# The DMA of the turned negated maxima goes from ScalarE's queue to SyncE's, out of two slots

## The chip, the cores and the metric

The kernel runs on the 8 cores of one Trainium2 chip. The cores work on their own and exchange nothing: core c takes batch c // 4 and a quarter of that batch's tokens. The metric is the device time of the slowest core in microseconds (us).

## The reference

The reference is a transformer block on x of 2 x 1024 x 512 (float32): x + attention(layernorm(x)), then that + FFN(layernorm(of it)).

- Attention has 32 query heads and 8 key/value heads of 16 columns each, rotary embedding on q and k, a causal mask and a softmax over the keys: `attn = softmax(where(causal, q @ k.T / 4, min))`, `out = attn @ v`, then a 512 x 512 projection.
- The FFN is `(silu(x @ Wg.T) * (x @ Wu.T)) @ Wd.T` with 1376 inner columns.

## The kernel before, in words

Each core owns 256 queries (32 of each of eight 128-row tiles) and computes keys and values of all 1024 tokens of its batch. The engines run programs of their own, written out by hand, and meet only through semaphores. The order of each program is the order of the work; nothing is planned at run time.

Until about 50 us the core normalises x, projects q, k and v, applies the rotation and splits q and k into three bf16 parts. These parts go to DRAM (`store_q`, `store_k`) and come back as stacked rows (`load_q`, `load_k`), because the split products of a head are packed into one matmul with 112 contraction rows. `load_q(c)` fetches the rows of two heads with three DMAs (192, 192 and 64 KB), and `stack_queries` on VectorE puts them into `q_stack`.

Then come the eight key/value heads n = 0 to 7, each in two passes:

1. Maxima. TensorE forms scores with keys along the columns (`max_scores`, line 1237), and VectorE takes each row's masked maximum (`max_unit`, line 964). GpSimd negates the 8 maxima of each partition and splits them into three bf16 parts (`split_neg_max`), so they are a tile `neg_max` of 128 partitions x 24.
2. Exponentials. TensorE forms scores again, now with keys along the partitions (`exp_scores`, line 1264), in 11 units e = 0 to 10. Three more contraction rows, 112 to 114 of `q_stack`, carry the negated maxima, so the matmul subtracts each query's maximum. ScalarE takes the exponential of each unit (`exp_unit`, line 724), and TensorE multiplies by the values (`times_values`, line 1287). Scores pass through a ring of three PSUM banks, which TensorE fills and ScalarE empties in the order of the list `RING`.

The maxima must therefore become rows of `q_stack` before the exponentials of their head. For head 0 this is done with matmuls. For heads 1 to 7 it is done during the exponentials of the head before. After unit e = 6 of head n - 1 TensorE transposes `neg_max` (`turn`, line 1251) into the ring's next bank. ScalarE's `neg_rows(n)` copies it to `neg_max_t` (24 x 128 bf16, line 734) and issues a DMA of 6 KB (line 737) that writes rows 112 to 114 of `q_stack[n % 4]`. The semaphore `neg_in` tells its landing. TensorE waits for it ahead of e = 0 of head n (line 1260). In `neg_rows` ScalarE also waits until the DMA of the head before has landed, as `neg_max_t` is a single slot.

SyncE issues all other DMAs, in one order: `load_q(2)` after `store_q(2)` has landed, then `store_q(3)`, two loads of `wo`, `load_q(3)`, and then a loop over n = 2 to 7. There it waits for `neg_in` of head n + 1 (line 459) and then issues bulk loads for the FFN: `own` at n = 2, `wo` at n = 3 and 4, two `load_up` of 512 KB each at n = 2 to 4, and two `load_wd` of 256 KB each from n = 4 on. After the heads come the last projection, the second layernorm and the FFN over 11 tiles.

Of the kernel before, what the change touches and what calls it, by code (L numbers as in the profile page):

```python
# [20 lines left out]
ACT = mybir.ActivationFunctionType  # L21
F32 = mybir.dt.float32
F32R = mybir.dt.float32r
BF16 = mybir.dt.bfloat16

P = 128
# [5 lines left out]
ST = SEQ // P  # L32
# [9 lines left out]
PARTS = 3  # L42
TERMS = [PARTS, PARTS, 1]
STACK = sum(TERMS) * HD
STACKM = STACK + PARTS
SLOTS = 4
# [9 lines left out]
ERING = 3  # L56
# [13 lines left out]
GCOLS = GH * GR  # L70
# [39 lines left out]
RING_AT = {what: i for i, what in enumerate(RING)}  # L110
# [27 lines left out]
def build(nc, x_keys, x_own, wqkv_t, wo_t, wgu_t, wd_t, cos_t, sin_t, masks, v_rows, out):  # L138

    with ExitStack() as ctx:  # L140
        def sem(name):
            return ctx.enter_context(nc.semaphore(name))

        def sb(name, shape, dt=F32, scope=ctx):
            return scope.enter_context(nc.sbuf_tensor(name, shape, dt))
# [12 lines left out]
        ring_ps = [ps[:, 4 + s, :] for s in range(ERING)]  # L158
# [12 lines left out]
        q_stack = [sb(f"q_stack{s}", [P, COLS], BF16) for s in range(SLOTS)]  # L171
# [7 lines left out]
        maxima = sb("maxima", [P, 2, ST])  # L179
        max_rest = sb("max_rest", [P, 2, ST])  # L180
        neg_max = sb("neg_max", [P, PARTS, ST], BF16)
        neg_max_t = sb("neg_max_t", [PARTS * ST, P], BF16)
        o_vals = sb("o_vals", [P, 2, OWN])
        o_sums = sb("o_sums", [P, 2, OWN])
        sums = sb("sums", [P, OWN])
# [103 lines left out]
        neg_in = [sem(f"neg_in{s}") for s in range(SLOTS)]  # L289
# [4 lines left out]
        ring_read = sem("ring_read")  # L294
# [56 lines left out]
        def neg_count(n):  # L351

            return 16 * (n // SLOTS + (n % SLOTS > 0))

        def wait_parts(engine, r):

            by_dve = r in SOON
            engine.wait_ge(part2_done[by_dve], part2_count(r, by_dve))
# [11 lines left out]
        def _(sp):  # L370
            def load_x(t):
                sp.dma_start(x_in[:, t, :], x_keys[t * P:(t + 1) * P, :]).then_inc(x_loaded[t], 16)
# [11 lines left out]
            def load_k(late):  # L384
                heads = HEADS_LOADED[late]
                for c in range(HALVES):
                    sp.wait_ge(k_stored[c], 16)
                row = 0
                for terms in TERMS:
                    src = (k_dram.rearrange("n d r t -> (d r) n t") if terms == PARTS else  # L390
                           k_dram[:, :, 0, :].rearrange("n d t -> d n t"))[:, heads, :]
                    sp.dma_start(k_stack[row:row + terms * HD, heads, :], src).then_inc(k_in[late], 16)
                    row += terms * HD

            def store_q(c):
                wait_parts(sp, ROPE_AT["q", c])
                for m in range(PARTS):
                    sp.dma_start(q_dram[m, :, 0, :].rearrange("d (h t) -> h d t", t=OWN)[c * 2 * GH:(c + 1) * 2 * GH, :, :],  # L398
                                 q_parts[:, m, c, :]).then_inc(q_stored[c], 16)

            def load_q(c):
                sp.wait_ge(q_stored[c], 16 * PARTS)
                if c >= 2:
                    sp.wait_ge(stack_done, 2 * (c - 1) - 1)
                row, cols = 0, slice(c * 2 * COLS, (c + 1) * 2 * COLS)
                for m, terms in enumerate(TERMS):
                    sp.dma_start(q_rows[c % 2][row:row + terms * HD, :, :, :].rearrange("p n h t -> p (n h t)"),  # L407
                                 q_dram[m, :, :, cols].to_broadcast([HD, terms, 2 * COLS])).then_inc(q_in[c % 2], 16)
                    row += terms * HD

            def load_wo(k):
                if k >= 2:
                    sp.wait_ge(wo_lo_done, k - 1)
                sp.dma_start(wo_raw[:, k % 2, :], wo_t[k * P:(k + 1) * P, :]).then_inc(wo_loaded[k % 2], 16)

            def load_up(i):
                s, r = i % URAW, inter_rows(i)
                if i >= URAW:
                    sp.wait_ge(up_lo_done, i - URAW + 1)
                sp.dma_start(up_raw[:, s, :, :, 0:r].rearrange("p w k c -> p (w k) c"),  # L420
                             wgu_t[:, i * P:i * P + r].rearrange("(k p) c -> p k c", p=P)).then_inc(up_loaded[s], 16)

            def load_wd(i):
                s, r = i % DRAW, inter_rows(i)
                if i >= DRAW:
                    sp.wait_ge(wd_lo_done, i - DRAW + 1)
                sp.dma_start(wd_raw[0:r, s, :], wd_t[i * P:i * P + r, :]).then_inc(wd_loaded[s], 16)

            load_x(0)
            load_x(1)  # L430
            load_w(0)
# [13 lines left out]
            store_q(1)  # L445
            load_q(1)
            load_k(1)
            store_q(2)
            load_q(2)
            store_q(3)  # L450
            for c in range(QC):
                sp.wait_ge(q_stored[c], 16 * PARTS)
# [3 lines left out]
            load_q(3)  # L456
            for n in range(2, NKV):
                if n + 1 < NKV:
                    sp.wait_ge(neg_in[(n + 1) % SLOTS], neg_count(n + 1))
                if n == 2:  # L460
                    sp.dma_start(own[:, :, :], x_own.rearrange("(a p) n -> p a n", p=P)).then_inc(own_in, 16)
                if n in (3, 4):
                    load_wo(n - 1)
                for i in range(2 * n - 4, min(2 * n - 2, URAW)):
                    load_up(i)
                for i in range(max(2 * n - 8, 0), min(2 * n - 6, DRAW)):
                    load_wd(i)
# [181 lines left out]
        def _(act):  # L649
# [76 lines left out]

            def neg_rows(n):

                s = n % SLOTS
                i = RING_AT["turn", n, 0]  # L730
                act.wait_ge(ring_filled, i + 1)
                if n >= 2:
                    act.wait_ge(neg_in[(n - 1) % SLOTS], neg_count(n - 1))
                act.activation(neg_max_t[:, :], ring_ps[i % ERING][0:PARTS * ST, 0:P // 2].bitcast(BF16), ACT.Copy
                               ).then_inc(ring_read, 1)
                act.wait_ge(ring_read, i + 1)
                act.dma_start(q_stack[s][STACK:STACKM, :].rearrange("m (g c) -> m g c", c=GCOLS), neg_max_t[:, :]
                              ).then_inc(neg_in[s], 16)

            def copy_o(n):  # L740

# [60 lines left out]
            for what, n, e in RING:  # L802
                if what == "turn":
                    neg_rows(n)
                else:
                    if n >= 1 and e == LAST_UNIT[0] + 1:
                        copy_o(n - 1)
                    exp_unit(n, e)
                    if (n, e) in LATE_PARTS:
                        part(*LATE_PARTS[n, e])  # L810
                    if e == NU - 2 and 2 <= n < 2 + KT:
                        wo_upper(n - 2)
                    if (n, e) in DOWN_UPPER:
                        down_upper(DOWN_UPPER[n, e])
# [313 lines left out]
        def _(pe):  # L1128
# [142 lines left out]
            def times_values(n, j):  # L1271
                tiles = list(dict.fromkeys(t for t, _, _ in STEPS[j]))
                pe.wait_ge(ring_read, RING_AT["exp", n, LAST_UNIT[j]] + 1)
                if j == 0 and n == 0:
                    pe.wait_ge(v_copied, 2 * HALVES)
                    pe.wait_ge(rotated, len(ROPES))
                if j == 0 and n >= 1:
                    pe.wait_ge(o_copied, 2 * n)
                if j == 0 and n == NKV - 1:
                    pe.wait_ge(max_read, ST * NKV)  # L1280
                for t in tiles:
                    v = v_all[:, t, n // 2, 2 * (n % 2):2 * (n % 2) + 2, :].rearrange("p b d -> p (b d)")
                    for h in range(GH):
                        head = probs_of(n, j, t).rearrange("p (g h r) -> p g h r", h=GH, r=GR)[:, :, h, :]
                        rows = slice(h * 2 * HD, (h + 1) * 2 * HD)
                        if n < NKV - 1:
                            mm = pe.matmul(o_ps[rows, GR * t:].rearrange("p (g r) -> p g r", r=GR), v, head,  # L1287
                                           start=(t == 0), stop=(t == ST - 1), skip_group_check=True)
                            continue
                        for a in range(OT):  # L1290
                            g0, g1 = max(t, a * ST // OT), (a + 1) * ST // OT
                            if g0 < g1:
                                mm = pe.matmul(o_last[a][rows, GR * (g0 - a * ST // OT):].rearrange("p (g r) -> p g r", r=GR), v,  # L1293
                                               head[:, g0 - t:g1 - t, :], start=(t == 0), stop=(t == g1 - 1),
                                               skip_group_check=True)
                mm.then_inc(pv_done, 1)
# [179 lines left out]
```

## Time and profile before

| | us |
|---|---|
| three runs | 201.12, 197.96, 199.43 (median 199.43) |
| profiled execution, span of its slowest core (core 3) | 198.4 |
| spans of the eight cores | 193.3, 195.2, 198.3, 198.4, 195.9, 198.0, 193.4, 194.1 |
| TensorE busy on core 3 | 166.3 (84%) |
| VectorE | 121.4 (61%) |
| ScalarE | 103.7 (52%) |
| GpSimd | 86.2 (43%) |

The span is counted from the first to the last instruction of a core. The profile gives no other time of that execution beside its span; the span is 1.0 us below the median of the three runs and inside their range. TensorE's busy time counts matmuls whose ends are modelled, so 84% is not 84% of its peak. A share of busy time says little about one stage; which wait ends last in a stage says more.

### The profile page before, as it was taken

To read this page: it belongs to the slowest core of one execution; us is meant where nothing else is said; L and a number is where in the kernel's file an instruction comes from. 1 tells how busy PE (TensorE), PEld (TensorE's weight loads), DVE (VectorE), ACT (ScalarE), POOL (GpSimd) and SP (SyncE) were. 2 spreads that over 40 slices of the span, in tenths; PEclk is the share of its full clock that TensorE was granted. 3 is DMA by queue.
4 is the path that set the end of the run, shared out by engine and by line. 5 is a ranking of instruction groups with operands and counts; after the bars stand their busy time and mean duration, and the time that the engine had idled before them with its cause. 6 is when DMAs were issued, how large, how long until landed. Compare 5 with 4: busy or idle time off the path is not lost.

```text
span 198.4 us, 3847 instructions; the slowest of 8 cores (193.3 to 198.4 us)
## 1 busy us (share of the span) xinstructions
PE 166.3 (84%) x1388; PEld 111.7 (56%) x1388; DVE 121.4 (61%) x279; ACT 103.7 (52%) x219; POOL 86.2 (43%) x130
## 2 busy tenths in 40 slices
PE   5379986899407998959999996989679999999993
PEld 4267765586102443314344342555379999999992
DVE  2389698696714494965769956934843555664222
ACT  3389536815401687735597776665574444343121
POOL 8892579302060263462054627645000555666300
PEclk9999999999955999985999999999979999999998
DMA  5998000574880013449092950484200451000002
GB/s 126 280 288 285 2 5 0 191 147 113 158 141 1 1 43 94 116 128 297 21 241 85 241 184 3 143 229 132 85 3 0 106 134 41 0 0 2 3 0 106
DMA packets 21728, 20.71 MB, mean 104 GB/s; under 512 B 2461, under 2 KB 16285, under 8 KB 21709
## 3 DMA queue, kind: packets, MB, share of 16 engines
q1 hardware_dynamic: 21520, 20.42, 37.7%
q8 instruction: 11, 0.18, 0.4%
q10 hardware_dynamic: 189, 0.04, 0.1%
q14 instruction: 8, 0.07, 0.1%
HBM read 18.32 MB, written 2.10 MB: 103 GB/s over the span
## 4 chain that ended last, share of the span: by engine, by line
PE 55%; DMA 16%; DVE 8%; POOL 6%; issue 6%; SPq 5%; ACT 3%; ACTq 0%; POOLq 0%
PE banks L1394 17%; PE banks L1264 8%; PE banks L1406 8%; PE banks L1287 7%; PE banks L1237 7%; DMA k_stack<-k_rows_dram 6%; DMA q_stack<-neg_max_t 4%; DMA x_in<-in_x_keys 3%; DMA q_rows_dram<-q_parts 3%; PE banks L1305 2%; SPq L407 2%; DVE stats L865 2%; PE banks L1267 1%; SPq L398 1%; PE banks L1293 1%
## 5 line engine op out<-in xcount | busy, mean ns | idle before, releaser
L964 DVE CUSTOM_DVE_ANT_0 masked<-banks,mask 128x1024 bf16<-128x1024 f32 (+3 forms) x64 | 46.3, 752 | 21.6 <-PE banks L1237 21.3
L724 ACT ACTIVATE probs<-banks 128x512 f32<-128x512 f32 (+3 forms) x88 | 42.8, 524 | 31.7 <-PE banks L1267 26.3
L1264 PE MATMUL banks<-q_stack,k_stack 115*128 115x512 bf16 (+1 forms) x96 | 32.1, 350 | 4.5 <-DMA q_stack<-neg_max_t 3.0
L1237 PE MATMUL banks<-k_stack,q_stack 112*128 112x512 bf16 (+1 forms) x96 | 27.2, 354 | 10.3 <-DMA k_stack<-k_rows_dram 8.2
L1394 PE MATMUL banks<-xn_hi,up_hi 128*128 128x256 f32 (+1 forms) x88 | 25.5, 290 | 0.1
L1394 PE MATMUL banks<-xn_lo,up_hi 128*128 128x256 f32 (+1 forms) x88 | 25.4, 288 | 0.0
L1394 PE MATMUL banks<-xn_hi,up_lo 128*128 128x256 f32 (+1 forms) x88 | 25.3, 288 | 0.0
L1287 PE MATMUL banks<-probs,v_all 128*32 128x256 f32 (+7 forms) x448 | 24.7, 305 | 0.0
L584 POOL CAST wd_hi<-wd_raw 128x512 fp32r<-128x512 f32 (+1 forms) x8 | 9.7, 1211 | 29.6 <-PE banks L1406 29.6
L1264 PEld LDWEIGHTS banks<-q_stack,k_stack 115*128 115x128 bf16 x96 | 9.5, 99 | 22.1 <-ACT probs L724 9.5
L1237 PEld LDWEIGHTS banks<-k_stack,q_stack 112*128 112x128 bf16 x96 | 8.6, 104 | 19.5 <-DMA k_stack<-k_rows_dram 8.5
L1394 PEld LDWEIGHTS banks<-xn_hi,up_hi 128*128 128x128 f32 (+1 forms) x88 | 17.2, 195 | 0.9 <-issue 0.5
L1045 DVE TENSOR_TENSOR up_lo<-up_raw,up_hi 128x1024 fp32r<-128x1024 f32 (+1 forms) x11 | 14.2, 1295 | 5.3 <-ACT up_hi L756 5.2
L1394 PEld LDWEIGHTS banks<-xn_lo,up_hi 128*128 128x128 f32 (+1 forms) x88 | 17.2, 195 | 0.4
L1394 PEld LDWEIGHTS banks<-xn_hi,up_lo 128*128 128x128 f32 (+1 forms) x88 | 17.2, 195 | 0.0
L586 POOL TENSOR_TENSOR wd_lo<-wd_raw,wd_hi 128x512 fp32r<-128x512 f32 (+1 forms) x11 | 14.5, 1325 | 5.7 <-ACT wd_hi L765 5.1
L1115 DVE TENSOR_TENSOR prod<-banks,gate 128x256 f32<-128x256 f32 (+1 forms) x11 | 4.7, 424 | 19.0 <-PE banks L1394 10.2
L1287 PEld LDWEIGHTS banks<-probs,v_all 128*32 128x32 f32 x448 | 8.7, 111 | 10.8 <-issue 5.8
L1267 PE MATMUL banks<-hidden,ident 128*128 128x128 bf16 x64 | 13.7, 227 | 0.0
L756 ACT ACTIVATE up_hi<-up_raw 128x1024 fp32r<-128x1024 f32 (+1 forms) x8 | 8.3, 1038 | 8.9 <-PE banks L1394 8.9
L844 ACT ACTIVATE gate<-banks 128x256 f32<-128x256 f32 (+1 forms) x11 | 4.2, 384 | 15.5 <-PE banks L1394 15.5
L531 POOL TENSOR_TENSOR w_lo<-w_raw,w_hi 128x512 fp32r<-128x512 f32 x6 | 8.6, 1440 | 7.4 <-ACT w_hi L652 7.4
(158 smaller groups left out, 340.6 us busy)
## 6 DMA issues: line engine op xcount, KB each, us to landing
up_raw<-in_wgu_t SPq DMA_DIRECT2D x10, 512.0 KB, 6.2
wd_raw<-in_wd_t SPq DMA_DIRECT2D x10, 256.0 KB, 3.0
x_in<-in_x_keys SPq DMA_DIRECT2D x8, 256.0 KB, 6.9
q_rows<-q_rows_dram SPq DMA_DIRECT2D x8, 192.0 KB, 3.7
k_stack<-k_rows_dram SPq DMA_DIRECT2D x2, 576.0 KB, 9.4
w_raw<-in_wqkv_t SPq DMA_DIRECT2D x1, 1024.0 KB, 10.8
wo_raw<-in_wo_t SPq DMA_DIRECT2D x4, 256.0 KB, 3.8
k_rows_dram<-k_parts SPq DMA_DIRECT2D x2, 384.0 KB, 3.2
```

The costliest lines, as they stand in the source:

```text
L531: pool.tensor_tensor(w_lo[:, :, cols], w_raw[:, :, cols], w_hi[:, :, cols].bitcast(F32), ALU.subtract).then_inc(w_lo_done, 1)
L584: pool.tensor_copy(wd_hi[0:r, s, :], raw).then_inc(wd_hi_done, 1)
L586: pool.tensor_tensor(wd_lo[0:r, s, :], raw, wd_hi[0:r, s, :].bitcast(F32), ALU.subtract).then_inc(wd_lo_done, 1)
L724: act.activation(probs[:, (NS * n + j) % PRING, at:at + cols], ring_ps[i % ERING][:, 0:cols], ACT.Exp, scale=SCALE).then_inc(ring_read, 1)
L964: dve.tensor_tensor_reduce(masked[:, i % MRING, 0:w], max_ps[:, b0:b0 + w], mask[:, SEQ - w:], 1.0, NEG, ALU.add, ALU.max, maxima[:, n % 2 ...
L1045: dve.tensor_tensor(up_lo[:, s, :, :, 0:r].rearrange("p w k c -> p (w k) c"), up_raw[:, i % URAW, :, :, 0:r].rearrange("p w k c -> p (w k) ...
L1237: mm = pe.matmul(max_ps[:, b0 + k0:b0 + k1], q_stack[s][0:STACK, g * GCOLS:(g + 1) * GCOLS], k_stack[0:STACK, n, k0:k1], start=True, stop= ...
L1264: mm = pe.matmul(ring_ps[i % ERING][:, at:at + cols], k_stack[0:STACKM, n, t * P:(t + 1) * P], q_stack[s][0:STACKM, q0:q0 + cols], start=T ...
L1267: mm = pe.matmul(ring_ps[i % ERING][:, at:at + GCOLS], ident16[:, :], hidden[:, :], start=False, stop=True)
L1287: mm = pe.matmul(o_ps[rows, GR * t:].rearrange("p (g r) -> p g r", r=GR), v, head, start=(t == 0), stop=(t == ST - 1), skip_group_check=True)
L1394: mm = pe.matmul(bank[0:r, :], b[:, s, w, k, 0:r], x[:, k, :], start=(k == 0 and p == 0), stop=(k == KT - 1 and p == 2))
L1406: mm = pe.matmul(y_ps[a], h[0:r, i % 2, a * P:(a + 1) * P], w[0:r, s, :], start=False, stop=(i == IT - 1 and p == 2), skip_group_check=True)
```

## The change

`neg_max_t` gets two slots, used by even and odd n. ScalarE's `neg_rows(n)` keeps the copy and loses the DMA, and the wait for the own copy ahead of that DMA. From n = 3 on it waits for the DMA of head n - 2, where it waited for that of head n - 1 from n = 2 on. SyncE gets `move_neg(n)`: it waits until ScalarE has copied, and issues the same 6 KB DMA. It stands behind `load_k(1)` for n = 1, behind `load_q(2)` for n = 2, and at the top of the loop for n = 3 to 7; so n = 3 stands behind `load_q(3)`.

```diff
-        neg_max_t = sb("neg_max_t", [PARTS * ST, P], BF16)
+        neg_max_t = sb("neg_max_t", [PARTS * ST, 2, P], BF16)
...
+            def move_neg(n):
+
+                s = n % SLOTS
+                sp.wait_ge(ring_read, RING_AT["turn", n, 0] + 1)
+                sp.dma_start(q_stack[s][STACK:STACKM, :].rearrange("m (g c) -> m g c", c=GCOLS), neg_max_t[:, n % 2, :]
+                             ).then_inc(neg_in[s], 16)
...
             load_q(1)
             load_k(1)
+            move_neg(1)
             store_q(2)
             load_q(2)
+            move_neg(2)
             store_q(3)
...
             load_q(3)
             for n in range(2, NKV):
                 if n + 1 < NKV:
+                    move_neg(n + 1)
                     sp.wait_ge(neg_in[(n + 1) % SLOTS], neg_count(n + 1))
...
             def neg_rows(n):
 
-                s = n % SLOTS
                 i = RING_AT["turn", n, 0]
                 act.wait_ge(ring_filled, i + 1)
-                if n >= 2:
-                    act.wait_ge(neg_in[(n - 1) % SLOTS], neg_count(n - 1))
-                act.activation(neg_max_t[:, :], ring_ps[i % ERING][0:PARTS * ST, 0:P // 2].bitcast(BF16), ACT.Copy
+                if n >= 3:
+                    act.wait_ge(neg_in[(n - 2) % SLOTS], neg_count(n - 2))
+                act.activation(neg_max_t[:, n % 2, :], ring_ps[i % ERING][0:PARTS * ST, 0:P // 2].bitcast(BF16), ACT.Copy
                                ).then_inc(ring_read, 1)
-                act.wait_ge(ring_read, i + 1)
-                act.dma_start(q_stack[s][STACK:STACKM, :].rearrange("m (g c) -> m g c", c=GCOLS), neg_max_t[:, :]
-                              ).then_inc(neg_in[s], 16)
```

## Rows read from the trace of the kernel before

**Rows 1.** Spans of cores with their mean granted TensorE clock.

```profile
core 3: 198.4 us, clock 0.946
core 5: 198.0 us, clock 0.954
```

**Rows 2.** Chain that ended last, core 3: start us, us, what.

```profile
73.95 3.39 DMA q_stack<-neg_max_t
...
83.17 5.12 DMA q_stack<-neg_max_t
```

**Rows 3.** Timeline of ScalarE, core 3: start us, us, queue, line, what, [idle before, releaser].

```profile
65.58 1.21 ACTq L737 DMA_DIRECT2D q_stack<-neg_max_t  x1
...
83.17 0.73 ACTq L737 DMA_DIRECT2D q_stack<-neg_max_t  x1
...
85.00 0.49 ACT L724 ACTIVATE probs<-banks 128x384 f32<-128x384 f32 x1 [0.28 <-PE banks L1267]
...
96.82 0.73 ACTq L737 DMA_DIRECT2D q_stack<-neg_max_t  x1
105.14 0.73 ACTq L737 DMA_DIRECT2D q_stack<-neg_max_t  x1
```

**Rows 4.** Timeline of TensorE, core 3: units e = 8 and 9 of heads 0 and 2.

```profile
65.86 0.39 PE L1264 MATMUL banks<-q_stack,k_stack 115*128 115x512 bf16 x1
...
66.97 0.34 PE L1264 MATMUL banks<-q_stack,k_stack 115*128 115x384 bf16 x1
...
83.39 0.39 PE L1264 MATMUL banks<-q_stack,k_stack 115*128 115x512 bf16 x1
...
84.50 0.34 PE L1264 MATMUL banks<-q_stack,k_stack 115*128 115x384 bf16 x1
```

**Rows 5.** Timeline of TensorE, core 3: first unit of heads 2 and 3.

```profile
77.48 0.38 PE L1264 MATMUL banks<-q_stack,k_stack 115*128 115x512 bf16 x1 [0.64 <-DMA q_stack<-neg_max_t]
...
88.43 0.59 PE L1264 MATMUL banks<-q_stack,k_stack 115*128 115x512 bf16 x1 [2.37 <-DMA q_stack<-neg_max_t]
```

**Rows 6.** Timeline of SyncE's queue, core 3: the DMAs of heads 1 to 4.

```profile
69.93 2.09 SPq L398 DMA_DIRECT2D q_rows_dram<-q_parts  x3
73.70 1.81 SPq L407 DMA_DIRECT2D q_rows<-q_rows_dram  x3
78.24 1.91 SPq L398 DMA_DIRECT2D q_rows_dram<-q_parts  x3
...
82.90 1.83 SPq L407 DMA_DIRECT2D q_rows<-q_rows_dram  x3
...
107.09 0.34 SPq L414 DMA_DIRECT2D wo_raw<-in_wo_t  x1
```

**Rows 7.** Timeline of VectorE, core 3: the copy that waits for the second-last load of queries.

```profile
78.33 0.43 DVE L973 COPY q_stack<-q_rows 112x1024 bf16<-112x1024 bf16 x1 [2.56 <-DMA q_rows<-q_rows_dram]
```

**Rows 8.** Windows, core 3: bounds, us, busy (x instructions) by engine, PEclk, DMA share, GB/s.

```profile
77.00:77.50 0.50, 0.02 (x1) 0.05 (x2) 0.00 (x0) 0.38 (x2) 0.00 (x0) 1.00 0.09 25
...
88.00:88.50 0.50, 0.07 (x1) 0.10 (x2) 0.00 (x0) 0.00 (x0) 0.43 (x2) 0.61 0.04 16
88.50:89.00 0.50, 0.50 (x3) 0.18 (x2) 0.00 (x0) 0.00 (x0) 0.42 (x2) 0.50 0.00 0
```

**Rows 9.** Timeline of core 5: queries' last load, head 3's wait, next DMA of maxima.

```profile
84.44 2.56 SPq L407 DMA_DIRECT2D q_rows<-q_rows_dram  x3
...
89.33 0.39 SPq L461 DMA_DIRECT2D own<-in_x_own  x1
...
79.46 0.38 PE L1264 MATMUL banks<-q_stack,k_stack 115*128 115x512 bf16 x1 [1.08 <-DMA q_stack<-neg_max_t]
...
89.45 0.38 PE L1264 MATMUL banks<-q_stack,k_stack 115*128 115x512 bf16 x1 [1.41 <-DMA q_stack<-neg_max_t]
...
94.93 0.73 ACTq L737 DMA_DIRECT2D q_stack<-neg_max_t  x1
```

**Rows 10.** Window of core 5, columns as in Rows 8.

```profile
89.50:90.00 0.50, 0.50 (x3) 0.14 (x3) 0.11 (x1) 0.02 (x1) 0.50 (x1) 1.00 0.02 8
```

## The prediction

> **What bounds the kernel now.** I first read the spans of the cores. The slowest, core 3 with 198.4 us, is also the one with the lowest granted clock; core 5 stands 0.4 us behind it [rows 1]. So the time hangs on the slowest of eight programs that are the same, and what slows one core alone counts only if that core ends last.
>
> Then the chain of waits on core 3. From 60 us on it is TensorE's work, broken twice by the DMA that this change moves: 3.39 us ahead of head 2 and 5.12 us ahead of head 3 [rows 2]. TensorE itself stands still for less, 0.64 and 2.37 us, since it still has work when the DMA is issued [rows 5]. The reader should see that only two of the seven transfers are waited for on this core. The one issued at 105.14 has landed by 107.09, when SyncE, which waits for it, goes on: 1.95 us with quiet queues [rows 3, 6]. So transfers 2 and 3 are slow because they share the DMA engines with `load_q(2)` and `load_q(3)`, issued from 73.70 and 82.90 [rows 6].
>
> Third, the clock. Core 3's granted clock reads 0.61 in the half microsecond in which the 2.37 us wait ends and 0.50, the 1.2 GHz level, in the next [rows 8]. From the first unit of head 3 to the next DMA of maxima core 3 takes 96.82 - 88.43 = 8.39 us [rows 3, 5]. Core 5, which had waited 1.41 us, takes 94.93 - 89.45 = 5.48 us for the same work [rows 9]. A fallen clock costs core 3 about 2.9 us there, more than the wait.
>
> **What the change removes.** ScalarE loses seven issues. They take 1.21 us for head 1 and 0.73 us for the others on these rows [rows 3], together about 1.21 + 6 x 0.73 = 5.6 us of its queue. The next exponential stands behind each. I cost this at nothing on the path, and the cover is TensorE. Between the start of unit 8 and that of unit 9 right after the issue, TensorE takes 66.97 - 65.86 = 1.11 us behind the issue of 1.21 us, and 84.50 - 83.39 = 1.11 us behind the issue of 0.73 us [rows 4]. An issue longer by half a microsecond moved nothing. Two exponentials later ScalarE is idle for 0.28 us until TensorE delivers [rows 3], so time that it gains is spent waiting there. If that cover were gone, all 5.6 us would come off.
>
> ScalarE's wait for the transfer of the head before goes too. A head lasts over 8 us, as 105.14 - 96.82 shows, and the longest of these transfers 5.12 us, so it holds nothing now and the second slot brings nothing: zero.
>
> **What it adds on SyncE.** Each of SyncE's comparable issues takes about 1.81 / 3 = 0.6 us [rows 6]. For head 1 it is idle from its last load of keys to 69.93, the copy is done by 65.58: no delay, and `store_q(2)`, queued behind it, is not due before 69.93 [rows 3, 6]. For heads 4 to 7 the loads of the loop before were issued a head earlier; I cost those at zero, with the caveat below. Two places remain.
>
> *Head 2.* The copy is ready at 73.95, but `move_neg(2)` stands behind the three issues of `load_q(2)`, which run from 73.70 to 75.51 [rows 3, 6]. So the issue comes 75.51 - 73.95 = 1.56 us later. Its landing can be bounded. With quiet queues it takes 1.95 us: 77.46, or 0.1 us later than the 77.34 of before (73.95 + 3.39). With the contended 3.39 us it is 78.90, 1.6 us later. The value I take comes from the load it now follows on the same queue: VectorE waits for `load_q(2)` and goes on at 78.33, so that landed at about 78.2 [rows 7]. The transfer on ScalarE's queue had overtaken it by 0.9 us. Issued last of four on one queue, it will land about when the third does: 78.2 to 78.3, **0.9 us later**. `store_q(3)`, queued behind, is not due before 78.24 [rows 6].
>
> Here the rows and the Trainium skill meet. Its page "DMA: Bandwidth & Descriptors", section "Queues, rings and completion order", says that SyncE and ScalarE each own a ring on each DMA engine, that an engine takes turns between rings, and that within a ring it consumes in order. This speaks against the change: the small transfer loses its turn. By that rule it cannot be served ahead of the load, as in my value. The same page, in "Issuing engines are not separate DMA queues", holds that issuing on several engines saves only the issue time; by that alone the sum would be the quiet bound, 0.1 us. The overtaking by 0.9 us agrees with the first.
>
> *Head 3.* `load_q(3)` is issued from 82.90 to 84.73 on core 3, and to 87.00 on core 5 [rows 6, 9]. The copy, later by head 2's delay, is ready at about 83.17 + 0.9 = 84.1, so the issue is at 84.8 on core 3. The queue is not empty before the window from 88.00 to 88.50, which still moves 16 GB/s; the next moves none [rows 8]. For head 2 the last traffic was in the window from 77.00 to 77.50 [rows 8] and the landing came about 0.7 us after its end; I take 0.6 to 0.7 us. So the landing is at 88.5 + 0.6 = 89.1, against 83.17 + 5.12 = 88.29: 0.8 us later. This is not added to head 2's 0.9; head 3 starts when the later of work and landing is there. On core 5 the last traffic is in the window to 90.00 [rows 10], so it lands at about 90.6 against 89.33: **1.3 us later**. Bounds: 84.8 + 1.95 = 86.8, after which head 3 is held by TensorE's own arrival, and 87.0 + 5.12 = 92.1 on core 5.
>
> *The clock.* TensorE reaches head 3 on core 3 at 88.43 - 2.37 = 86.06, and now 0.9 later, at 87.0. Its wait becomes 89.1 - 87.0 = 2.1 us or less, and head 2's wait grows to 0.64 + 0.9 = 1.5 us. On core 5 the two become 1.08 + 0.9 = 2.0 and 90.6 - (89.45 - 1.41 + 0.9) = 1.7 us [rows 9]. The waits are evened out between the heads. A fall at head 2 is mostly hidden, because the lost 2.9 us are spent while the transfer of head 3 is still under way.
>
> **Sum.** Core 3: 198.4 + 0.8, less 2.9 if the clock holds at head 3, 196.3 to 199.2 us. Core 5: 198.0 + 1.3 = 199.3 us, and it becomes the slowest. Against the profiled execution's own span of 198.4 that is + 0.9 us. The span stands 1.0 us below the median of the runs, 199.43, so I carry the difference over: **200.3 us**.
>
> **Rivals.**
>
> *The clock holds and nothing else happens (chance 0.25).* The transfer of head 3 lands at the quiet bound, and the core that ends last loses its fall of the clock: up to 0.8 - 2.9 = -2.1 us, so 197.3 to 199.4 us. For it: core 3 owes its place to that fall. Against it: core 5 is only 0.4 us behind and had no fall at this place.
>
> *It turns slower (0.11).* One place: the transfer of head 3 on a core like core 5. Issued at 87.0, it again takes 5.12 us and lands at 92.1. That is 2.8 us later than now, TensorE waits over 3 us, and the clock falls where it had held, for 2.9 more. Core 5 gains 5.7 us, 0.4 of which are its distance to core 3: 199.43 + 5.3 = 204.7 us. It decides from a landing at about 90.8 together with a fall. For it: the 5.12 us of core 3, and issues of `load_q(3)` that stretch to 2.56 us on core 5. Against it: the 5.12 us began while most of the load was still to be moved.
>
> *ScalarE was the pace after all (0.04).* 5.6 us come off: 193.8 us. The equal 1.11 us speak against it.
>
> *The change shows nothing (0.10).* The DMA is hidden in both forms, or what decides the slowest core is elsewhere: 199.4 us. The differences between cores after head 3 speak for it; the two waits ahead of heads 2 and 3 against.
>
> **The numbers.** The forecast has a chance of 0.50, and its own range is 199.3 to 202.3 us (the bounds of head 2, 0.1 to 1.6, and one fall of the clock that isn't hidden). With the first and last rivals the range for 8 in 10 is 197.2 to 203.2 us; the upper end takes in a fall on the core that decides, 1.3 + 2.9 less 0.4, about 3.8 us. A difference of under 2%, 4 us, can hardly be told from none here. Faster than that is only the rival of ScalarE and a tail, 0.05; slower the second rival, 0.11; within, 0.84.
>
> **What would show it.** Right: on SyncE's timeline the DMA of head 2 starts at the end of `load_q(2)` (75.5 on core 3) and that of head 3 at the end of `load_q(3)`; TensorE's wait ahead of head 2 rises to about 1.5 us; the step from unit 8 to unit 9 stays at 1.11 us; heads 5 to 7 keep their length. Wrong: heads 5 to 7 shorter by 0.5 us or more each (ScalarE was the pace); head 2 starting within 0.2 us of now (the queue's order doesn't matter); or waits at heads 4 or 6, where loads of up to 1.5 MB may still stand ahead on the same queue, the caveat left above. Which cores show a fallen clock around 80 and 90 us decides the rest.

## The result and the profile after

| | before | after |
|---|---|---|
| median of 20 runs | 199.31 us | 200.75 us |
| span of the profiled execution's slowest core | 198.4 us (core 3) | 199.1 us (core 0) |
| mean of the eight spans | 195.8 us | 196.9 us |

The ratio after to before is 1.0086 with a 95% interval of 1.0055 to 1.0117: 1.7 us slower (1.1 to 2.3), within 2% and clear of noise. Ratios here leave out executions in which one half of the chip ran slower or which lie over 1.5% above the fastest of their kernel (two of six in e9, five of twelve in e3), so they need not be the ratio of the medians.

The forecast was 200.3 us, + 0.9 us. The direction is right; the size was half of what was measured. The cores of the changed kernel, with their mean granted clocks:

```profile
core 0: 199.1 us, clock 0.946
...
core 3: 196.1 us, clock 0.970
core 4: 198.8 us, clock 0.946
core 5: 194.6 us, clock 0.945
```

SyncE's queue on core 0 (start, us, queue, line, what). The DMA of the maxima is now L433. It starts where `load_q(2)` and `load_q(3)` end, as forecast, and where the queue is quiet it lands 99.77 - 97.75 = 2.0 us after its issue, against 1.95 before [rows 3, 6]:

```profile
73.65 1.87 SPq L407 DMA_DIRECT2D q_rows<-q_rows_dram  x3
75.57 0.85 SPq L433 DMA_DIRECT2D q_stack<-neg_max_t  x1
...
83.01 3.50 SPq L407 DMA_DIRECT2D q_rows<-q_rows_dram  x3
86.55 0.83 SPq L433 DMA_DIRECT2D q_stack<-neg_max_t  x1
...
97.75 0.79 SPq L433 DMA_DIRECT2D q_stack<-neg_max_t  x1
99.77 0.35 SPq L414 DMA_DIRECT2D wo_raw<-in_wo_t  x1
```

TensorE on core 0: first unit of head 2, units 8 and 9 of that head, first unit of head 3. These answer to rows 4 and 5. The wait ahead of head 3 is 3.20 us, where core 3 had 2.37 before [rows 5]; the step between units 8 and 9 is still 84.77 - 83.65 = 1.12 us:

```profile
77.94 0.38 PE L1270 MATMUL banks<-q_stack,k_stack 115*128 115x512 bf16 x1 [0.96 <-DMA q_stack<-neg_max_t]
...
83.65 0.39 PE L1270 MATMUL banks<-q_stack,k_stack 115*128 115x512 bf16 x1
84.77 0.34 PE L1270 MATMUL banks<-q_stack,k_stack 115*128 115x384 bf16 x1
...
89.51 0.59 PE L1270 MATMUL banks<-q_stack,k_stack 115*128 115x512 bf16 x1 [3.20 <-DMA q_stack<-neg_max_t]
```

ScalarE on core 0. The copy of the maxima ends at 83.40, and the next exponential no longer stands behind an issue. ScalarE is then idle for 0.47 us ahead of unit 9, where it was for 0.28 [rows 3]. The time it was given went into waiting:

```profile
83.15 0.25 ACT L743 ACTIVATE neg_max_t<-banks 24x128 bf16<-24x128 bf16 x1
83.30 0.25 ACT L734 ACTIVATE probs<-banks 128x128 f32<-128x128 f32 x1
84.19 0.60 ACT L734 ACTIVATE probs<-banks 128x512 f32<-128x512 f32 x1 [0.64 <-PE banks L1273]
85.26 0.49 ACT L734 ACTIVATE probs<-banks 128x384 f32<-128x384 f32 x1 [0.47 <-PE banks L1273]
```

The chain of waits on core 0 shows what stands between that copy and head 3 (start, us, what): three issues, of which the second alone takes 2.23 us, then the transfer with 2.83 us.

```profile
83.01 0.61 SPq L407
83.66 2.23 SPq L407
85.93 0.58 SPq L407
86.55 2.83 DMA q_stack<-neg_max_t
```

Windows of core 0 (columns as in rows 8). The granted clock falls to 0.50 inside the wait, before any work of head 3:

```profile
88.00:88.50 0.50, 0.00 (x0) 0.00 (x0) 0.00 (x0) 0.07 (x1) 0.50 (x1) 1.00 0.54 115
88.50:89.00 0.50, 0.00 (x0) 0.00 (x0) 0.00 (x0) 0.00 (x0) 0.50 (x2) 0.82 0.03 4
89.00:89.50 0.50, 0.00 (x0) 0.02 (x1) 0.00 (x0) 0.00 (x0) 0.50 (x2) 0.50 0.00 0
```

A core can also pay at head 2. Core 5 waits 1.43 us there and its clock is at 0.50 in the following window. Its copy for head 3 then starts at 83.23, when all of `load_q(3)` has been issued (81.08 + 1.85 = 82.93). SyncE issues at once (83.51), and there is no wait for the transfer ahead of head 3. SyncE's queue, TensorE's wait, and the window, all of core 5:

```profile
76.48 0.38 PE L1270 MATMUL banks<-q_stack,k_stack 115*128 115x512 bf16 x1 [1.43 <-DMA q_stack<-neg_max_t]
...
81.08 1.85 SPq L407 DMA_DIRECT2D q_rows<-q_rows_dram  x3
83.51 0.83 SPq L433 DMA_DIRECT2D q_stack<-neg_max_t  x1
...
78.00:80.00 2.00, 2.00 (x23) 1.05 (x22) 1.21 (x6) 1.56 (x4) 0.00 (x0) 0.50 0.32 86
```

### The profile page after: what moved, and what is told of

The parts are those of the page before. It is cut to its first block, busy times and chain, and to the rows that moved or that the text cites. A ratio compares the mean times of both kernels' runs of the same rounds, so it can differ in the third digit from the quotient of the medians.

```text
span 199.1 us, 3846 instructions; the slowest of 8 cores (193.8 to 199.1 us)
## 1 busy us (share of the span) xinstructions
PE 165.6 (83%) x1388; PEld 111.2 (56%) x1388; DVE 120.7 (61%) x279; ACT 103.9 (52%) x219; POOL 85.8 (43%) x130
## 4 chain that ended last, share of the span: by engine, by line
PE 55%; DMA 14%; SPq 7%; DVE 7%; POOL 6%; issue 5%; ACT 3%; POOLq 0%; ACTq 0%
PE banks L1400 16%; PE banks L1270 8%; PE banks L1412 8%; PE banks L1293 7%; PE banks L1243 6%; DMA k_stack<-k_rows_dram 6%; DMA q_rows_dram<-q_parts 4%; SPq L407 3%; DMA x_in<-in_x_keys 3%; PE banks L1311 2%; SPq L398 2%; DVE stats L871 2%; DMA q_stack<-neg_max_t 1%; PE banks L1273 1%; PE banks L1299 1%
## 5 line engine op out<-in xcount | busy, mean ns | idle before, releaser
L734 ACT ACTIVATE probs<-banks 128x512 f32<-128x512 f32 (+3 forms) x88 | 43.3, 521 | 30.7 <-PE banks L1273 25.4
L1121 DVE TENSOR_TENSOR prod<-banks,gate 128x256 f32<-128x256 f32 (+1 forms) x11 | 4.7, 425 | 18.9 <-PE banks L1400 10.1
L585 POOL TENSOR_TENSOR wo_lo<-wo_raw,wo_hi 128x512 fp32r<-128x512 f32 x4 | 5.1, 1268 | 16.6 <-ACT wo_hi L767 16.6
```

What stands on the lines that cost most here:

```text
L734: act.activation(probs[:, (NS * n + j) % PRING, at:at + cols], ring_ps[i % ERING][:, 0:cols], ACT.Exp, scale=SCALE).then_inc(ring_read, 1)
```

## One table for all kernels

On each core's ScalarE timeline the starts of the seven copies of maxima mark the heads. The table has the mean over the eight cores of the time between consecutive copies. From the copy for head 2 to that for head 3 lies the wait ahead of head 2, and so on. The next column counts the cores whose granted clock between 76 and 100 us is below 1.00. Each kernel's stages come from one profiled execution, the ratios from 6 to 20 executions. The experiments ran on three chips (e1 to e4, e5 to e8, e9 to e12), each group beside the kernel before on the same chip. The changed kernel itself was repeated only in the last group.

| kernel | copy 2 to 3 | 3 to 4 | 4 to 5 | cores with a fall | ratio to before (95%) |
|---|---|---|---|---|---|
| before | 9.41 | 10.53 | 8.40 | 3 | 1 |
| after | 10.17 | 11.38 | 8.46 | 7 | 1.0086 (1.0055 to 1.0117) |
| e12, the same again | 9.63 | 12.32 | 8.44 | 7 | 1.0147 (1.0101 to 1.0192) |
| e9, head 2 alone | 11.19 | 8.97 | 8.42 | 5 | 1.0106 (1.0061 to 1.0151) |
| e10, head 3 alone | 9.15 | 13.17 | 8.32 | 8 | 1.0150 (1.0092 to 1.0208) |
| e3, heads 2 and 3 | 10.47 | 9.83 | 8.50 | 4 | 1.0002 (0.9953 to 1.0050) |
| e2, all but 2 and 3 | 9.62 | 10.02 | 8.56 | 2 | 0.9977 (0.9944 to 1.0010) |
| e4, slots only | 9.16 | 9.72 | 8.37 | 1 | 0.9974 (0.9937 to 1.0011) |
| e1, ahead of the loads | 11.70 | 8.67 | 8.70 | 7 | 1.0072 (1.0031 to 1.0114) |
| e5, and late copy of queries | 9.27 | 9.08 | 8.68 | 0 | 0.9947 (0.9910 to 0.9983) |
| e8, between the loads | 9.63 | 9.05 | 8.39 | 0 | 0.9960 (0.9929 to 0.9990) |
| e6, load behind | 9.32 | 9.12 | 10.01 | 1 | 1.0017 (0.9986 to 1.0047) |
| e7, both loads behind | 9.40 | 8.93 | 10.51 | 2 | 1.0032 (0.9997 to 1.0067) |
| e11, combined | 9.49 | 9.55 | 8.32 | 1 | 1.0019 (0.9977 to 1.0061) |

In the changed kernel the two stages grow by 0.76 and 0.85 us, 1.6 together, and the next by 0.06; the two after it, of heads 5 to 7, do not grow. The mean of the eight spans grows by 1.1 us. A single stage of a single execution says little: the same kernel gave 10.17 and 11.38 us once and 9.63 and 12.32 the other time. The sum of the two says more: 21.6 and 22.0 us for the changed kernel, 19.9 for the kernel before, and 19.6 and 18.9 for e2 and e4.

Core by core the growth is mostly falls of the clock. The stage 3 to 4 lasts 8.87 to 9.83 us on the five cores of the kernel before that keep their clock in it, and 11.51 to 13.64 on the three that fall. In the changed kernel it is 8.87 to 9.70 us on three cores and 11.72 to 14.32 on five. The stage 2 to 3 averages 9.41 us before. In the changed kernel it averages 9.72 on the six cores without a fall in it and lasts 11.35 and 11.67 on cores 5 and 6, which fell at head 2. An estimate from these figures: the two more falls at head 3 and the two at head 2 make about 1.3 of the 1.6 us (2/8 of 3.3 and of 1.8). The cores that fall are also the ones that waited long, so this share includes some of the waiting.

## The experiments

The theory, from the prediction: the loss is the place of two issues behind `load_q(2)` and `load_q(3)` in SyncE's program and queue, paid at heads 2 and 3, while ScalarE's freed time is worth nothing. The rivals: SyncE's issue is slow everywhere; contention decides, whatever the place; ScalarE's time is worth something.

**e2, e3, e4: which part of the change.** In all three a constant says which heads SyncE serves, and ScalarE issues the others from the two slots. The heads are (1, 4, 5, 6, 7) in e2, (2, 3) in e3 and none in e4:

```diff
+                if n not in BY_SYNC:
+                    act.wait_ge(ring_read, i + 1)
+                    act.dma_start(q_stack[n % SLOTS][STACK:STACKM, :].rearrange("m (g c) -> m g c", c=GCOLS),
+                                  neg_max_t[:, n % 2, :]).then_inc(neg_in[n % SLOTS], 16)
```

> The changed kernel, but ScalarE issues the DMAs of heads 2 and 3 as before, from the two slots; SyncE keeps those of heads 1 and 4 to 7. Place theory: ratio to the kernel before 1.000 within 0.3%, since ScalarE's five freed issues (4.1 us of its queue) hide and SyncE's issues cost nothing at heads 4 to 7. Rival, ScalarE's time is worth something: ratio 0.98 to 0.995. Rival, the loss is spread over all heads: ratio about 1.006.

> Only the DMAs of heads 2 and 3 go to SyncE, at the changed kernel's two places; ScalarE issues the other five. Place theory: the whole loss of the change, ratio 1.006 to 1.011 to the kernel before. Rival, the loss is spread over all heads: about 1.002 to 1.003.

> Only the two slots and the later wait of ScalarE; it issues all seven DMAs as before. Both theories: no difference, ratio 0.997 to 1.003. It would differ only if the wait for the DMA of the head before had held ScalarE.

e2 and e4 gave 0.9977 and 0.9974. Between them lie only five issues moved from ScalarE to SyncE, and they differ by less than either interval is wide. So ScalarE's freed time at these heads and SyncE's issues there are together worth nothing that can be measured. Each by itself is not separated, but the stages of heads 5 to 7 (8.88, and 9.47 before against 9.28 after) show no loss that a gain could hide. e3 was inconclusive: 1.0002 with an upper end of 1.0050 shows no loss, though its stage at head 2 is 1.06 us longer than before and four clocks fell. The expected 1.006 did not come. The evidence is weak: the medians of all its executions and of those beside it are 200.58 and 199.71 us, 0.4% apart. I asked again with e9, e10 and e12.

**e9, e10, e12: the halves and the whole, side by side.** `BY_SYNC` is (2,) in e9 and (3,) in e10; e12 is the changed kernel.

> Two slots, ScalarE issues all DMAs of maxima but head 2's, which SyncE issues behind load_q(2). If each of the two places costs as the stages of the changed kernel's profile say (0.8 us from copy to copy at each), the ratio is 1.002 to 1.005 to the kernel before, and the stage from the copy of head 2 to that of head 3 lasts about 10.2 us on the mean of the cores against 9.4. Rival, head 3 alone costs: ratio 1.000 or less.

> Two slots, ScalarE issues all but head 3's, which SyncE issues behind load_q(3). By the same reasoning 1.002 to 1.005, with the stage from the copy of head 3 to that of head 4 at 11 us or more against 10.5. Rival, head 2's delay makes the issue of head 3 free, or the reverse: then without head 2's delay the issue is waited for in full and this kernel alone shows the whole 1.006 to 1.009.

> The changed kernel itself, beside the two halves and on the same chip. Ratio 1.006 to 1.011, as measured before. If the halves e9 and e10 add up to it, the loss is theirs; if they sum to less, heads 1 and 4 to 7 or the two together have a share.

Head 2 alone costs 1.1%, head 3 alone 1.5%, the whole 1.5%. The halves do not add up; together they would be 2.6%. The hiding that core 5 showed above is the likely reason. In e9 five cores fall at head 2; four of them then wait for nothing ahead of head 3 and the fifth 0.21 us. In e10, without head 2's delay, all eight cores wait 1.97 to 4.50 us ahead of head 3 and all eight fall, and the issue comes 2.9 us after the start of the copy on average, against 1.9 in the changed kernel. On core 5 of e10 ScalarE's copy starts at 83.57, `load_q(3)` takes SyncE 3.69 us, and TensorE stands still for 4.50 us. Timelines of SyncE and TensorE:

```profile
83.83 3.69 SPq L408 DMA_DIRECT2D q_rows<-q_rows_dram  x3
87.56 0.85 SPq L436 DMA_DIRECT2D q_stack<-neg_max_t  x1
...
91.24 0.58 PE L1277 MATMUL banks<-q_stack,k_stack 115*128 115x512 bf16 x1 [4.50 <-DMA q_stack<-neg_max_t]
```

My expectation of 1.002 to 1.005 for each half was too low, and so were the stages: 11.19 us for e9 where I had 10.2. For e10 the rival named beside it comes nearest, but the loss is larger than its 1.006 to 1.009. The whole is 1.0086 in one comparison and 1.0147 in the other, whose intervals hardly meet; the median of the kernel before was 199.3 us in the first and 198.4 in the second, that of the changed kernel 200.75 and 200.57. The size of the loss is therefore known only to about half a per cent.

**e1 and e5: issued first, on the same queue.** e1 puts `move_neg(2)` and `move_neg(3)` ahead of the loads:

```diff
-            load_q(2)
             move_neg(2)
+            load_q(2)
...
-            load_q(3)
+            move_neg(3)
+            load_q(3)
```

> The changed kernel, but SyncE issues the DMA of heads 2 and 3 ahead of load_q(2) and load_q(3) instead of behind them. Place theory (the loss is the place behind those loads, in SyncE's program and in its queue): both transfers land about 2.0 to 2.6 us after their issue, head 3's wait shrinks from 1.8 to 3.2 us to under 0.5, the clock stays up there; head 2 starts no later than in the kernel before, though VectorE then waits 0.9 us longer for load_q(2). Time 1 to 3 us below the changed kernel, 197.5 to 199.7. Rival, SyncE's issue is slow as such (0.73 to 0.88 us and its wait): the time stays at 200.5 to 201. Rival, contention with bulk traffic whatever the order: transfers still take 3 to 5 us and the time is that of the kernel before, 199.3, or more.

The transfers did what the theory says: on none of the eight cores does TensorE wait for them at head 2 or 3. The time did not: 1.0072. `load_q(2)` is now issued 1.17 us after the start of the copy, where the changed kernel issued it about 0.15 ahead of it, so about 1.3 us later. VectorE stands ahead of head 3's last maxima waiting for it, with TensorE behind. Core 4 of e1, VectorE and TensorE:

```profile
80.10 0.43 DVE L981 COPY q_stack<-q_rows 112x1024 bf16<-112x1024 bf16 x1 [4.30 <-DMA q_rows<-q_rows_dram]
...
81.76 0.59 PE L1245 MATMUL banks<-k_stack,q_stack 112*128 112x512 bf16 x2 [2.48 <-DVE maxima L972]
```

A wait of 2.48 us took the place of the one removed (1.70 to 2.48 on the eight cores), and seven clocks fell. e5 tests that reading by letting VectorE do the maxima first:

```diff
-                    if g == 3 and n + 1 < NKV and n >= 1:
+                    if g == (0 if n == 3 else 3) and n + 1 < NKV and n >= 1:
```

> As e1_neg_first (SyncE issues the DMA of heads 2 and 3 ahead of load_q(2) and load_q(3)), and VectorE copies the queries of head 4 into q_stack behind three of head 3's four last maxima instead of ahead of them, so that it no longer waits for load_q(2) when head 2 starts. If e1's loss (TensorE waited 1.7 to 2.5 us for VectorE in head 2) came from load_q(2) landing 1.1 us later, that wait falls below 0.6 us and the time to 197 to 198.5, ratio 0.985 to 0.995. If it came from SyncE's issues as such, the ratio stays at 1.007.

The same core of e5. The maxima (L972) start with the head, the copy (L981) waits 0.20 us, and TensorE has no such wait in that head:

```profile
78.86 0.69 DVE L972 CUSTOM_DVE_ANT_0 masked<-banks,mask 128x512 bf16<-128x512 f32 x1 [1.71 <-PE banks L1245]
...
80.76 0.43 DVE L981 COPY q_stack<-q_rows 112x1024 bf16<-112x1024 bf16 x1 [0.20 <-DMA q_rows<-q_rows_dram]
```

No core lost its clock between 76 and 100 us, and the ratio is 0.9947: faster than the kernel before by 0.5%, with all seven issues on SyncE. "SyncE's issue is slow as such" falls with it. How much of the 0.5% is the late copy alone is not shown, as no run has it without the other changes; in the kernel before TensorE waited 0.23 to 1.32 us for VectorE there on four cores.

**e8: the time of issue, or the place in the queue.** The DMA goes between the first and second of the load's three:

```diff
-            load_q(3)
+            load_q(3, lambda: move_neg(3))
...
                     row += terms * HD
+                    if m == 0:
+                        between()
```

> The changed kernel, with the DMA of heads 2 and 3 between the first and the second of the three DMAs of load_q(2) and load_q(3). It is issued about 0.5 us after ScalarE's copy, nearly when ScalarE would have issued it, but on SyncE's queue behind the first 192 KB. If the time of issue is what costs (1.6 to 3 us in the changed kernel), the waits at heads 2 and 3 fall to those of the kernel before or less and the ratio is about 0.998 to 1.002. If the place in the queue behind other data is what costs, the transfer still lands 3 us or more after its issue and the ratio is 1.004 to 1.009.

It came out at 0.996, on the side of the time of issue and slightly past it, with VectorE's order as it was and all seven issues on SyncE. On core 5 the copy starts at 84.55, the issue at 85.04, behind two loads of `wo` and 192 KB on the same queue, and TensorE goes on at 88.62 after 0.90 us of waiting:

```profile
83.15 1.15 SPq L416 DMA_DIRECT2D wo_raw<-in_wo_t  x2
84.40 0.59 SPq L407 DMA_DIRECT2D q_rows<-q_rows_dram  x1
85.04 0.81 SPq L435 DMA_DIRECT2D q_stack<-neg_max_t  x1
...
88.62 0.38 PE L1272 MATMUL banks<-q_stack,k_stack 115*128 115x512 bf16 x1 [0.90 <-DMA q_stack<-neg_max_t]
```

The kernel before had the same core issue the transfer at nearly the same time on ScalarE's own queue, and TensorE went on at 89.45 [rows 9]:

```profile
85.15 0.73 ACTq L737 DMA_DIRECT2D q_stack<-neg_max_t  x1
```

So 3.6 us from issue to the first unit on the shared queue, 4.3 us on the queue of its own. All cores that wait ahead of head 3 say the same: 3.36 us on the mean of seven in e8 (3.12 to 3.58), 4.57 on the mean of six in the kernel before (4.15 to 5.26). What I had taken for an advantage of ScalarE's queue is none here. A likely reason, which no run isolates: the data issued after the transfer stands behind it on the shared queue and beside it on the other.

**e6 and e7: the loads moved instead.** Both start from the kernel before, with ScalarE issuing. e6 issues `load_q(3)` once head 3's transfer has landed; e7 also holds `load_q(2)` until head 2's copy is made and has e5's late copy of queries:

```diff
-            load_q(3)
             for n in range(2, NKV):
                 if n + 1 < NKV:
                     sp.wait_ge(neg_in[(n + 1) % SLOTS], neg_count(n + 1))
+                if n == 2:
+                    load_q(3)
```

> The kernel before, with one difference: load_q(3) is issued after the DMA of head 3's maxima has landed, not ahead of it. ScalarE issues that DMA. Contention theory (head 3's transfer takes 4 to 5 us because load_q(3) moves at the same time): it takes 2 to 3 us, TensorE's wait ahead of head 3 vanishes on all cores, and with it the fall of the clock there; ratio 0.985 to 0.995. Rival, the wait is due to the two wo loads or to a fixed cost: TensorE still waits over 1 us and the ratio is 1.00.

> As e6_load_behind, and load_q(2) is issued only when ScalarE has copied head 2's maxima, and VectorE's copy of head 4's queries comes behind three of head 3's maxima as in e5. Head 2's transfer is then on its own queue and starts level with the load. Contention theory: head 2's wait falls from 0.5 to 1.0 us to below 0.3 as well; ratio 0.98 to 0.99. Rival, at head 2 the load still meets the transfer: as e6.

The waits ahead of head 3 vanished on all cores of both kernels, and no time was gained (1.0017, 1.0032). The load of 448 KB is now issued just ahead of `own` and two `load_up`, and all eight cores of both kernels wait for the transfer of head 4 (0.85 to 2.27 us): the stage 4 to 5 grows from 8.40 to 10.01 and 10.51 us. In e7 six cores also still waited 0.41 to 0.84 us at head 2, where I had expected under 0.3; the rival "as e6" holds. Core 2 of e6, TensorE ahead of head 4; it waited 2.27 us:

```profile
96.84 0.38 PE L1265 MATMUL banks<-q_stack,k_stack 115*128 115x512 bf16 x1 [2.27 <-DMA q_stack<-neg_max_t]
```

Contention is the likely reason, then, but moving the traffic moves the wait.

**e11: an attempt at the best of both.** Head 2 as in e5, head 3 as in e8, and `own` loaded at n = 5.

> SyncE issues all seven. Head 2's goes ahead of load_q(2), and VectorE copies head 4's queries late, as in e5. Head 3's goes between the first and the second DMA of load_q(3), as in e8, and the load of own (512 KB) moves from the loop's n = 2 to n = 5, to leave head 4 free of it. If the waits that e5 and e8 each still had (head 4 up to 1.5 us in e5, head 3 up to 0.9 us in e8) are what is left, ratio 0.990 to 0.994; if they cost no more than noise, 0.995, as e5 and e8.

It missed: 1.0019, with an interval that holds 1 and no gain over e5 or e8. One core shows a reason. On core 0 the copy starts at 80.95, but the first 192 KB take SyncE 1.60 us to issue instead of 0.6, and the clock fell after a wait of 1.58 us:

```profile
81.21 1.60 SPq L407 DMA_DIRECT2D q_rows<-q_rows_dram  x1
82.86 0.80 SPq L435 DMA_DIRECT2D q_stack<-neg_max_t  x1
...
85.69 0.38 PE L1273 MATMUL banks<-q_stack,k_stack 115*128 115x512 bf16 x1 [1.58 <-DMA q_stack<-neg_max_t]
```

Anything on SyncE ahead of the small DMA can be stretched. Core 3 shows another loss. Its stage 3 to 4 lasts 11.72 us at full clock: TensorE waits 1.06 us for the transfer and then twice 1.02 us for ScalarE, which had itself waited 3.14 us for a load of `wo`. Whether the two explain the whole miss is open.

## Why the prediction was right or wrong

*ScalarE's 5.6 us are worth nothing:* right. The step stayed at 1.12 us, the idle time ahead of unit 9 grew, the stages of heads 5 to 7 kept their length, and e2 against e4 shows no difference.

*Second slot and later wait, zero:* right by e4 (0.9974, interval to 1.0011).

*Heads 1 and 4 to 7, zero:* right by e2. The caveat showed in small: waits of 0.73 and 0.26 us ahead of head 4 on cores 3 and 6 of the changed kernel.

*Head 2, 0.9 us later:* nearly the size. From the copy's start to the first unit core 0 took 77.94 - 73.81 = 4.13 us; the mean of the eight cores is 4.59, against 3.88 for the six cores of the kernel before that waited: 0.7 us. The landing does fall together with that of `load_q(2)`: on core 0 VectorE goes on at 78.14, TensorE at 77.94, and the two lie within 0.2 us of each other on all eight cores. The Trainium skill's "DMA: Bandwidth & Descriptors", section "Queues, rings and completion order", has the ring consumed in order, and that landing agrees. But I drew from it that the loss of ScalarE's own queue is a price, and e8 contradicts this. The price is the 1.5 us by which the issue is late (75.57, against a copy that ends at 73.81 + 0.25). About half comes back in flight: from issue to first unit it is 2.84 us on the mean of the eight cores, against 3.60 on the six before. The Trainium skill's other section that I named, "Issuing engines are not separate DMA queues" of the same page, has several issuing engines save only issue time. e2 against e4 agrees, with nothing gained or lost. The quiet bound that I set beside it, 1.95 us from issue to landing, came at neither head: from issue to first unit it is at least 2.37 us.

*Head 3, 0.8 to 1.3 us later:* near the size on the mean, by wrong parts. From the copy's start to the first unit the five cores that waited took 5.47 us on the mean, against 4.85 for six before: 0.6 us. e10 has 5.97: 1.1 us. For core 0, which ended last, the term was mis-sized: 89.51 - 83.15 = 6.36 us against 4.53 before, 1.8 us more. Two parts were wrong. I let the copy slide by head 2's 0.9 us while the load stood still, which left 0.7 us from the copy to the issue on core 3. On core 0 the copy moved by 0.13 us (83.15 against 83.02 before) and the load by 0.12. And I took 1.83 us for the load's three issues there, the shortest of the eight cores before, whose mean is 2.53; the mean of the changed kernel is 2.52, and core 0 took 3.50. So the small DMA left 86.55 - 83.40 = 3.15 us after its copy on core 0. An issue time was taken for a constant, where rows 9 already showed that it is not. Against that the flight was shorter than before: 2.97 us from issue to first unit on the mean of the five cores, where it was 4.57.

*The clock "holds at head 3":* this step failed for the changed kernel, and by the estimate above it made the larger part of the loss. I saw that the waits would be evened out and took that for a saving. Head 3's waits did not shrink: they were 1.26 to 2.37 us on six cores before and 1.81 to 3.20 us on five after. Seven of eight cores fell instead of three, five of them at head 3. The price of a fall comes in two sizes. Core 0 takes 97.47 - 89.51 = 7.96 us from the first unit of head 3 to the next copy, 2.8 us more than core 5 before, for which rows 9 give 5.48 up to the issue and so about 5.2 up to the copy; core 4 takes 8.10. Cores 1, 2 and 7 take 6.70 to 6.76, only 1.5 us more. Core 3 before paid the larger price, from which I took 2.9 us; cores 2 and 4 before paid the smaller one (6.75 and 6.76 us).

*A fall at head 2 hides head 3's:* right, by cores 5 and 6, by e9, and by halves that do not add up. It would also explain why the whole is not worse than its head 3 half.

*Who ends last:* I named core 5; it was core 0. Which core is unlucky changes from one execution to the next, and naming one was false precision. Core 0 did what the slower rival describes (a wait of over 3 us, then a fall), but for the late issue and not for a slow transfer, and its span was 199.1 us, against 193.3 in the kernel before; as that core had been among the fastest, the slowest core's time rose far less. That the median stayed inside the forecast's own range is in part luck: the sum had core 5 end last, with a late landing and no fall, and core 0's 5.8 us were mostly hidden by its good place before. The ends of that range do not follow from the terms it names either: 0.1 and 1.6 us on the median of 199.43 give 199.5 and 201.0, and a fall of 2.9 on top 203.9.

So the place, the lateness of the two issues and the sign were right, the clock's part had the wrong sign, and the size was short by half. The table's count of fallen clocks goes with the ratio: 0 or 1 in e4, e5 and e8, all below 1; 7 or 8 in e1, e10, e12 and the changed kernel, all above 1.006. e9, with 5, is at 1.0106; e3, with 4 and no clear loss, and e11 and e6, with 1 each and no gain, show that it isn't everything. It is an association; no run held the waits and changed the clock alone.

**Open:** why e3 shows no clear loss where its parts, run on another chip, do; what decides whether a wait costs the clock, since its length alone does not; why one issue of a load takes 2.23 us and its neighbours 0.6; what the late copy of queries gives alone; what a better version than e5 and e8 would be.

## What to carry to other kernels

Moving a small, urgent DMA to another engine's program is a change of place in that program: add up every issue ahead of it, at the longest duration that any core shows, and not only the transfer. Put it ahead of the bulk loads and then ask who was waiting for those loads, as VectorE was in e1. Freed time on an engine that is idle a moment later is worth nothing, while a wait on TensorE can cost another 1.5 to 2.9 us through its clock, as it did at head 3 on five cores here.

## What the hardware showed that I had not expected

- The issue of one 192 KB load on SyncE took 0.6 us mostly and 2.23 us on core 0 of the changed kernel. Three issues of a load took from 1.83 us (core 3 before) to 3.69 us (core 5 of e10).
- A 6 KB transfer issued behind 192 KB on the same queue reached TensorE 3.6 us after its issue (e8, core 5; 3.36 on the mean of seven cores); on a queue of its own, beside the same loads, 4.3 us (core 5 before; 4.57 on the mean of six).
- The granted clock of core 0 fell to 0.50 inside a 3.20 us wait, while on core 5 of the kernel before it had stood at its full level through 1.41 us. The length of one wait does not decide it. Core 5 of the changed kernel fell after 1.43 us, and core 1 of e3 kept its clock through 2.61 us, as TensorE's line and the window behind it show:

```profile
79.00 0.38 PE L1277 MATMUL banks<-q_stack,k_stack 115*128 115x512 bf16 x1 [2.61 <-DMA q_stack<-neg_max_t]
...
80.00:82.00 2.00, 2.00 (x27) 1.05 (x26) 1.61 (x9) 1.79 (x5) 0.23 (x1) 1.00 0.20 54
```
